# Last pass of a four-block MetaFormer kernel: column chunks of 448 in place of 392, with one odd chunk in the last run

### What does this kernel compute?

```python
xt = x.reshape(T, H)                                  # T = 3136, H = 512
probs = softmax(xt @ w_router); topk_p, topk_idx = top_k(probs, 4)
gate = (xt @ w_gate).reshape(T, K, I)                 # K = 8, I = 256
up = (xt @ w_up).reshape(T, K, I)
basis = silu(gate) * up
mixed = einsum('tek,tki->tei', mix[topk_idx], basis)
out = einsum('teh,te->th', einsum('tei,ih->teh', mixed, w_down), coeff)
out = out + shared(xt)                                # shared feed-forward layer
```

### Which lines change?

The chunks of the last pass, up to the last run, have 448 columns: four in each run of the first half (1792 columns), three in each of the second half (1344 columns). The last run goes back to the bounds of the output's chunks: one chunk of 168 columns (1792 to 1960) and three of 392. `sgk` and `prod` grow with the chunks, and the semaphore counts follow through `count`. The first half now reaches into columns that the third clearing of `acc` covers, so VectorE waits for that clearing within the first-half runs. The split of the next run's weights stays after the second chunk: it is in the middle of a first-half run, and after two of three chunks in the second half. The output chunks, loads, fetches and stores keep their order and size.

```diff
--- before.py
+++ after.py
@@ -203,8 +203,10 @@
     kwh = [at(f"kwh{i}", oG + 16384 * i, [P, 2, CT, I], F32R) for i in range(2)]
     kwl = [at(f"kwl{i}", oG + 16384 * i + 8192, [P, 2, CT, I], F32R) for i in range(2)]
     kraw = at("kraw", oW - 12544, [P, 2, CT, I], F32)
-    sgk = at("sgk", oW - 4352, [P, 2, TC], F32)
-    prod = at("prod", oW + 40768, [P, 2, TC], F32)
+    WC = TOK // 7
+    sgk = at("sgk", oW - 4352, [P, 2, WC], F32)
+    prod = at("prod", oW + 40768, [P, 2, WC], F32)
+    assert oW + 40768 + 8 * WC <= oG and 8 * WC <= 4352
     wdh = at("wdh", oG + 32768, [P, IT, C], F32R)
     wdl = at("wdl", oG + 36864, [P, IT, C], F32R)
     wdraw = at("wdraw", oG + 40960, [P, IT, C], F32)
@@ -1773,7 +1775,21 @@
         sem("wd_loaded"), sem("wd_split"), sem("ac_split"), sem("out_sum"), sem("out_added"))
     y_back, stored = [sem(f"y_back{i}") for i in range(NFIN)], [sem(f"stored{i}") for i in range(NFIN)]
     HC = NCH // 2
-    PC = HC * IT
+    WIDE = (4, 3)
+    PC = WIDE[0] * IT
+    LAST = [(WIDE[0] * WC, 5 * TC - WIDE[0] * WC)] + [(c * TC, TC) for c in range(HC + 1, NCH)]
+    def count(p, half, c, f):
+        return ((p - K * half) * WIDE[half] + K * WIDE[0] * half + c) * IT + f
+    def wide_columns(half, c):
+        return ds(c * WC + half * WIDE[0] * WC, WC), WC
+    def last_columns(c):
+        start, width = LAST[c]
+        return slice(start, start + width), width
     KSPLIT = 3
     wgv = w_gate.rearrange("(t p) n -> p t n", p=P)
     wuv = w_up.rearrange("(t p) n -> p t n", p=P)
@@ -1848,46 +1864,55 @@
                   lambda t: ach[:, c % 2, t, :], lambda t: acl[:, c % 2, t, :], IT).then_inc(out_sum, 1)
     def basis_tensor(pe):
-        def chunk(p, half, par, c, out_chunk=None):
-            vh, vl = xparts(c + half * HC)
+        def chunk(p, half, par, c, span, out_chunk=None):
+            columns_at, n = span
             pe.wait_ge(k_split, p * KSPLIT + KSPLIT)
             for f in range(IT):
-                m = (p * HC + c) * IT + f
+                m = count(p, half, c, f)
                 pe.wait_ge(acc_ready, m + 1)
                 fs = slice(f * P, (f + 1) * P)
-                three(banks[f][:, 0:TC], lambda t: kwh[par][:, 0, t, fs], lambda t: kwl[par][:, 0, t, fs], vh, vl, CT)
-                mm = three(banks[2 + f][:, 0:TC], lambda t: kwh[par][:, 1, t, fs], lambda t: kwl[par][:, 1, t, fs], vh, vl, CT)
+                for side in range(2):
+                    mm = three(banks[2 * side + f][:, 0:n], lambda t: kwh[par][:, side, t, fs], lambda t: kwl[par][:, side, t, fs],
+                               lambda t: xhi[:, t, columns_at], lambda t: xlo[:, t, columns_at], CT)
                 if f == 0:
                     pe.wait_ge(acc_ready, m + IT)
                     pe.wait_ge(y_ready, NCH + 1)
-                    mm = nc.tensor.matmul(banks[4][:, 0:TC], mixcol(par), cst[:, ds(c * TC + half * HALF, TC)], start=True, stop=True)
+                    mm = nc.tensor.matmul(banks[4][:, 0:n], mixcol(par), cst[:, columns_at], start=True, stop=True)
                 mm.then_inc(gu_ready, 1)
                 if f == 0 and out_chunk is not None:
                     output_tensor(pe, out_chunk)
         def run(p, k, half, par, out_chunk):
-            with pe.Fori(0, HC) as c:
-                chunk(p, half, par, c)
+            with pe.Fori(0, WIDE[half]) as c:
+                chunk(p, half, par, c, wide_columns(half, c))
             if out_chunk is not None:
                 output_tensor(pe, out_chunk)
         def last_run(p, par):
             for c in range(HC):
-                chunk(p, 1, par, c, HC + c - 1 if c >= 1 else None)
+                chunk(p, 1, par, c, last_columns(c), HC + c - 1 if c >= 1 else None)
             output_tensor(pe, NCH - 1)
         pe.wait_ge(cst_ready, NCH)
         passes(pe, run, last_run)
     def basis_scalar(act):
-        with act.Fori(0, 2 * K) as p:
-            with act.Fori(0, HC) as c:
-                for f in range(IT):
-                    m = (p * HC + c) * IT + f
-                    act.wait_ge(gu_ready, m + 1)
-                    act.wait_ge(acc_ready, m + 1)
-                    nc.scalar.activation(sgk[:, f, :], banks[f][:, 0:TC], ACT.Silu).then_inc(k_silu, 1)
+        def chunk(p, half, c, n):
+            for f in range(IT):
+                m = count(p, half, c, f)
+                act.wait_ge(gu_ready, m + 1)
+                act.wait_ge(acc_ready, m + 1)
+                nc.scalar.activation(sgk[:, f, 0:n], banks[f][:, 0:n], ACT.Silu).then_inc(k_silu, 1)
+        with act.Fori(0, K) as p:
+            with act.Fori(0, WIDE[0]) as c:
+                chunk(p, 0, c, WC)
+        with act.Fori(K, 2 * K - 1) as p:
+            with act.Fori(0, WIDE[1]) as c:
+                chunk(p, 1, c, WC)
+        for c in range(HC):
+            chunk(2 * K - 1, 1, c, last_columns(c)[1])
     def split_basis(dve, p, k, par):
@@ -1898,18 +1923,19 @@
         nc.vector.tensor_tensor(kwl[par][:], kraw[:], kwh[par][:].bitcast(F32), ALU.subtract).then_inc(k_split, 1)
     def basis_vector(dve):
-        def chunk(p, half, c, out_chunk=None):
+        def chunk(p, half, c, span, out_chunk=None):
+            columns_at, n = span
             for f in range(IT):
                 if f == IT - 1 and out_chunk is not None:
                     output(out_chunk)
-                m = (p * HC + c) * IT + f
+                m = count(p, half, c, f)
                 dve.wait_ge(k_silu, m + 1)
-                nc.vector.tensor_tensor(prod[:, f, :], sgk[:, f, :], banks[2 + f][:, 0:TC], ALU.mult).then_inc(k_prod, 1)
+                nc.vector.tensor_tensor(prod[:, f, 0:n], sgk[:, f, 0:n], banks[2 + f][:, 0:n], ALU.mult).then_inc(k_prod, 1)
                 dve.wait_ge(k_prod, m + 1)
-                nc.vector.tensor_tensor(prod[:, f, :], prod[:, f, :], banks[4][:, 0:TC], ALU.mult).then_inc(k_scaled, 1)
+                nc.vector.tensor_tensor(prod[:, f, 0:n], prod[:, f, 0:n], banks[4][:, 0:n], ALU.mult).then_inc(k_scaled, 1)
                 dve.wait_ge(k_scaled, m + 1)
-                a = acc[:, f, ds(c * TC + half * HALF, TC)]
-                nc.vector.tensor_tensor(a, a, prod[:, f, :], ALU.add).then_inc(acc_ready, 1)
+                a = acc[:, f, columns_at]
+                nc.vector.tensor_tensor(a, a, prod[:, f, 0:n], ALU.add).then_inc(acc_ready, 1)
         def split_down():
@@ -1942,21 +1968,26 @@
                 split_down()
             if out_chunk is not None:
                 split_acc(out_chunk)
-            with dve.Fori(0, HC // 2) as c:
-                chunk(p, half, c)
+            with dve.Fori(0, 2) as c:
+                chunk(p, half, c, wide_columns(half, c))
+            if half == 0:
+                dve.wait_ge(acc_zeroed, 3)
             if not isinstance(p, int):
                 split_basis(dve, p + 1, (k + 1) & (K - 1), 1 - par)
             else:
                 split_basis(dve, p + 1, k + 1, 1 - par)
-            with dve.Fori(0, HC // 2) as c:
-                chunk(p, half, c + HC // 2)
+            if half == 0:
+                with dve.Fori(2, WIDE[0]) as c:
+                    chunk(p, half, c, wide_columns(half, c))
+            else:
+                chunk(p, half, 2, wide_columns(half, 2))
             if out_chunk is not None:
                 output(out_chunk)
         def last_run(p, par):
             for c in range(HC):
-                chunk(p, 1, c, HC + c - 1 if c >= 1 else None)
-                dve.wait_ge(acc_ready, p * PC + (c + 2) * IT)
+                chunk(p, 1, c, last_columns(c), HC + c - 1 if c >= 1 else None)
+                dve.wait_ge(acc_ready, count(p, 1, c, 0) + 2 * IT)
                 split_acc(HC + c)
             output(NCH - 1)
```

### Where does the old version spend its time?

The page is one execution under the profiler, slowest core; times in us unless marked ns, Lnnn a source line. Parts: engine busy times, 40 slices in busy tenths (PEclk is TensorE's granted clock), DMA queues, the critical chain, the costliest instruction groups (busy, mean ns, idle before and its releaser), DMA issues.

```text
span 1751.3 us, 25614 instructions
## 1 busy us (share of the span) xinstructions
PE 1647.1 (94%) x9064; PEld 1576.6 (90%) x9064; DVE 1101.3 (63%) x1750; ACT 523.5 (30%) x790; POOL 250.1 (14%) x146
## 2 busy tenths in 40 slices
PE   5969788899999999999979999999999999999996
PEld 3756657699999999999879999999999999999996
DVE  4989889777777777466745565544544455554454
ACT  2233122323344333478753534211111111111110
POOL 1222322212222221000042422000000000000000
PEclk7767576899999999999989999999999999999998
DMA  7442331000000000000001001120010012100797
GB/s 175 108 94 86 79 107 27 17 1 1 0 0 0 0 0 25 25 31 19 0 1 38 19 19 37 43 79 24 24 48 24 24 61 69 41 24 24 67 121 58
DMA packets 111177, 71.63 MB, mean 41 GB/s; under 512 B 74212, under 2 KB 102806, under 8 KB 110998
## 3 DMA queue, kind: packets, MB, share of 16 engines
q1 hardware_dynamic: 106327, 70.87, 18.8%
q10 hardware_dynamic: 4800, 0.09, 0.2%
HBM read 56.70 MB, written 16.19 MB: 42 GB/s over the span
## 4 chain that ended last, share of the span: by engine, by line
PE 88%; DVE 6%; issue 3%; ACT 1%; POOL 0%; ACTq 0%; DVEq 0%; POOLq 0%
PE bank L1484 42%; PE bank L1127 10%; PE bank L1117 10%; PE bank L1306 8%; PE bank L1577 4%; PE bank L789 3%; PE bank L281 2%; PE bank L773 2%; PE bank L324 2%; PE bank L288 1%; PE bank L752 1%; PE bank L275 1%; DVE XN L336 1%; DVE gate L961 1%; PE bank L1864 1%
## 5 line engine op out<-in xcount | busy, mean ns | idle before, releaser
L1484 PE MATMUL bank<-xhi,kwl 128*128 (+1 forms) x1024 | 349.5, 341 | 0.0
L1484 PE MATMUL bank<-xhi,kwh 128*128 (+1 forms) x1024 | 348.3, 340 | 1.2 <-ACT cst L1594 1.2
L1484 PE MATMUL bank<-xlo,kwh 128*128 (+1 forms) x1024 | 348.6, 340 | 0.0
L1907 DVE TENSOR_TENSOR prod<-sgk,bank 128x392 f32<-128x392 f32 x128 | 71.9, 562 | 271.4 <-ACT sgk L1890 271.4
L1890 ACT ACTIVATE sgk<-bank 128x392 f32<-128x392 f32 x128 | 63.8, 498 | 528.3 <-PE bank L1864 272.7
L1484 PEld LDWEIGHTS bank<-xhi,kwh 128*128 128x128 f32 x1024 | 192.7, 188 | 1.4 <-issue 1.4
L1484 PEld LDWEIGHTS bank<-xlo,kwh 128*128 128x128 f32 x1024 | 192.5, 188 | 0.0
L1484 PEld LDWEIGHTS bank<-xhi,kwl 128*128 128x128 f32 x1024 | 192.2, 188 | 0.0
L1127 PE MATMUL bank<-HH,wq 128*128 128x392 f32 x512 | 184.4, 360 | 5.3 <-DVE HL L1192 5.3
L1117 PE MATMUL bank<-XH,wq 128*128 128x392 f32 x512 | 172.1, 344 | 3.0 <-DVE XH L972 3.0
L1127 PE MATMUL bank<-HL,wq 128*128 128x392 f32 x512 | 174.2, 340 | 0.0
(11 more groups left out here) (216 smaller groups left out, 2861.7 us busy)
## 6 DMA issues: line engine op xcount, KB each, us to landing
cwraw<-in_L_conv_conv_w SPq DMA_DIRECT2D x16, 576.0 KB, 3.8
kraw<-in_L_ffn_w_gate SPq DMA_DIRECT2D x16, 512.0 KB, 3.6
kraw<-in_L_ffn_w_up SPq DMA_DIRECT2D x16, 512.0 KB, 4.8
y_d<-XC SPq DMA_DIRECT2D x8, 784.0 KB, 3.9
fin<-y_d SPq DMA_DIRECT2D x8, 784.0 KB, 8.1
out<-fin SPq DMA_DIRECT2D x32, 196.0 KB, 10.7
X<-in_x SPq DMA_DIRECT2D x12, 392.0 KB, 6.3
raw<-in_L_ffn_up_kernel SPq DMA_DIRECT2D x8, 512.0 KB, 5.3
```

The source lines that it names most:

```text
L1484: mm = nc.tensor.matmul(dst, w(t), v(t), start=t == 0 and k == 0, stop=t == n - 1 and k == 2)
L1907: nc.vector.tensor_tensor(prod[:, f, :], sgk[:, f, :], banks[2 + f][:, 0:TC], ALU.mult).then_inc(k_prod, 1)
```

### How fast was the old version?

| | |
|---|---|
| median of 3 runs | 1754.43 us (1751.55 to 1754.5) |
| the profiled execution, its span | 1753.1 us, 1751.3 us |
| busy in the span: TensorE, VectorE, ScalarE | 94%, 63%, 30% |
| chain that ended last: TensorE | 88% of the span |
| last pass begins, last addition into `fin` | 1140.8 us, 1741.5 us |
| from 1200 to 1700 us: TensorE busy, granted clock | 100%, 1.00 |
| TensorE's gap ahead of the very last output projection | 4.04 us (1731.6 to 1735.7) |
| granted clock from 1735.6 to 1738.4, from 1738.6 to 1741 | 0.50, 1.00 |
| out<-fin stores: issue to landing, median over all, between 1637 and 1678 us | 10.7 us, 13.5 us |

### What happened to the run time?

The kernel now needs 0.57% more time.

| | before | after |
|---|---|---|
| median (lowest to highest) | 1754.47 us (1751.55 to 1756.02, 6 runs) | 1764.7 us (1763.06 to 1765.98, 6 runs) |
| ratio, with 95% interval | | 1.0057 [1.0046, 1.0068] |
| the profiled execution, its span | 1753.1 us, 1751.3 us | 1765.19 us, 1763.4 us |
| matmuls | 9064 | 8721 |

The kernel became slower by about 10 us, though 343 matmuls are gone.

The account below looks back on a forecast made before the run. The prediction took TensorE to bound the last pass and summed -5.3 (fewer matmuls) + 1.3 (168-column chunk) + 6.9 (stall) + 1.2 (low clock) + 0.7 (vector chains) = +4.8 us, giving 1759 us, range 1746 to 1766.

Parts of the forecast that it names:

- the stall: Last run: TensorE waits about 7 us for the addition that needs y for chunk 4; 6.9 us in the sum.
- TensorE's stream: Last pass: the 15.5 ns over streaming belong to each matmul, so removing 343 matmuls saves 5.3 us.
- The strongest way to the other side: Last pass: 179 ns is a floor, 448 columns take 187 ns, about 38 us saved, about 1727 us; faster had 0.2.
- The 168-column chunk: Last run: a weight load bounds its short matmuls near 112 ns, giving back about 1.3 us.
- Net of the pass: Last pass: 5.3 us saved by fewer matmuls, less 1.3 us for the 168-column chunk and 0.7 us for vector chains.
- longer vector chains: Vector operations on the wider chunks: they add some 0.7 us.
- The moved fetch: Last runs: stores and fetch of y follow the weight split; TensorE needs the addition about 47 us after it.
- The step that failed: Last runs: from the weight split to the landing of y, DMA sets 53 us, and they stay.
- The low clock: Behind the stall: TensorE restarts at a lower clock, about 1.2 us more, judged by the 4 us gap in the tail.

Follow-up runs that it names:

- run 15: Not a follow-up run: the fifteenth of 16 runs in the kernel's last pass; the split of its weights ended at 1637.2 us before and 1650.2 us after the change.

### Why the prediction had the direction right and the stall too small

The main cause of the outcome: TensorE waits 12.2 us in the last run for the addition of the first output tile of chunk 4, since y (the shared layer's result) for that chunk is fetched too late, and then runs 14 matmuls at half clock, 2.2 us more. The wide chunks themselves make the pass 2.3 us shorter up to the second chunk of the last run. With the stores ahead of that fetch issued earlier, and the wide chunks kept, the wait was gone and the kernel took 1752.47 us, 0.9989 [0.998, 0.9998] of the kernel before, where the changed kernel had taken 1764.7 us. The same early stores in the kernel before, with its old chunks, changed nothing (1754.28 us, 1.0002 [0.9993, 1.0011]). With those stores held back by 21 us in the kernel before, its old chunks kept, the same wait appeared (13.4 us) and it took 1770.14 us.

Point by point:

- **TensorE's stream.** The prediction let the 15.5 ns over pure streaming belong to each matmul, so that 343 matmuls fewer save 5.3 us. That was right: matmuls of 392 columns start every 179 ns and those of 448 every 202 ns, which is 15.5 and 15.6 ns above 163.3 and 186.7 ns of streaming at 2.4 GHz. The strongest way to the other side, a floor of 179 ns that columns don't raise, would have shown 187 ns for 448 columns, their streaming time alone; it did not exist. (The prediction put the gain by such a floor at about 38 us; from 179 and 187 ns it comes to about 41 us. No measured number depends on it.) The Trainium skill, page "TensorE: Matmul & The Clock Gate", section "Back-to-back issue gap", puts an isolated warm gap at N/2.4 + 2.5 ns. For 448 columns that is an estimate of 189 ns; this trace, where each matmul has a weight load of its own, shows 202 ns, and the measurement decides.
- **The 168-column chunk.** It was to give back 1.3 us, because a weight load was taken to bound such short matmuls near 112 ns. Its matmuls start 111 ns apart, as the timeline of the changed kernel shows (starts 0.11 us apart, where 168 columns stream in 70 ns):

```profile
1684.53 0.27 PE L1486 MATMUL bank<-xhi,kwh 128*128 128x168 f32 x1
1684.64 0.28 PE L1486 MATMUL bank<-xlo,kwh 128*128 128x168 f32 x1
1684.75 0.28 PE L1486 MATMUL bank<-xhi,kwl 128*128 128x168 f32 x1
```

  No run here changed the weight load, so that it is the bound is not shown. The Trainium skill, page "TensorE: Matmul & The Clock Gate", section "LDWEIGHTS (loading the stationary operand)", puts a weight load at columns / 1.2 ns. For 128 columns that is an estimate of 107 ns; the 111 ns of the trace lie 4 ns above it.
- **Net of the pass.** 5.3 less 1.3 less 0.7 us for longer vector chains made 3.3 us saved; 2.3 us were measured from the first matmul to the last run's second chunk (556.17 to 553.84 us). Which of the three terms holds the missing 1.0 us was not taken apart.
- **The moved fetch.** The prediction saw that the stores and the fetch of y hang on VectorE's split of the weights of run 15 (of 16), that shorter runs bring TensorE's need 47 us behind that split, and that DMA sets the landing. TensorE stopped 46.9 us after the split (1650.2 to 1697.1), so that step held.
- **The step that failed:** from the end of that split to the landing of y the prediction counted 53 us, and said "DMA sets those 53 us and they stay". They became 58.5 us (1650.2 to 1708.7): the 16 stores took 43.58 us to issue against 40.40 us, and the fetch 13.84 us to land against 11.8 us. So the stall was 12.2 us, not 6.9 us. Why the same 3.2 MB took longer stays open. From the first of 16 stores in a row to the landing, two kernels with 448-column chunks (the changed one, and the one with the split a chunk earlier) took 57.5 and 56.7 us, and two with 392 (the kernel before, and the one with the stores held back) 52.2 and 53.0 us. But with the early stores, where only eight stood in a row, the stores were issued in 18.92 us beside wide chunks and 19.62 us beside the old ones; only the fetch was slower again (13.9 against 12.0 us). So the width is not shown to be the cause.
- **The low clock.** It cost 2.2 us, not 1.2: the size was taken from the 4.04 us gap ahead of the last output projection, where 8 matmuls ran slow, and 14 did behind the 12.2 us gap.

Stall and clock together were 8.1 us in the sum and 14.4 us in the trace, 6.3 us more, and the pass saved 1.0 us less. Together that is the 7.3 us between the 4.8 us forecast and the 12.1 us by which the two profiled executions differ; between the medians the change is 10.2 us. Both misses went the same way, so the direction owes nothing to their cancelling.

### What carries over to other kernels?

Where a transfer is triggered by progress in the loop and used a fixed amount of work later, a faster loop brings the use closer and does nothing to shorten the transfer. Read the slack between landing and use from the trace (9 us here) and subtract what the change takes out between trigger and use (16 us here: TensorE needed the addition 63 us behind the split before, and 47 us after). Such a transfer can be moved to an earlier trigger together with the speedup; here issuing the stores between earlier weight loads turned a loss of 10 us into a gain of just under 2. And the duration of a transfer is no constant: the same stores and fetch took 52.2 to 57.5 us in four traces here. So take a range from several stretches of the trace, not one value.

### What did the hardware show that was not expected?

- At 2.4 GHz (granted clock 1.00) each fp32r matmul in this stream, with a weight load of its own, takes 15.5 ns over its streaming time, the same at 392 columns (179 ns) and 448 (202 ns). At 1.2 GHz matmuls of 392 columns start 327 ns apart, which is streaming alone. What the 15.5 ns are was not tried.
- Behind the same 4.04 us gap in the tail the low clock lasted differently: the 24 matmuls took 5.83 us in the kernel before, and with early stores 6.09 us with the old chunks and 6.92 us with the wide ones. Such a tail can hide a gain of a microsecond.
